# Two layer norms' normalising steps done by ScalarE from a scale and a bias, with VectorE making the bias

### What does this kernel compute?

```python
def _layernorm(x, axis=-1, eps=1e-05):
    m = jnp.mean(x, axis=axis, keepdims=True)
    v = jnp.var(x, axis=axis, keepdims=True)
    return (x - m) / jnp.sqrt(v + eps)
...
x = L0_attn_hidden_states                       # (8, 512, 128)
h = _layernorm(x, axis=-1) * (1 + ca) + sa      # sa, ca, ga, sb, cb, gb: (8, 1, 128)
x = x + ga * _L0_attn_ref(h, ...)   # projections, conv, softplus, scan over 512 tokens of
                                    # 256 x 16 states, readout, gate, output projection
h = _layernorm(x, axis=-1) * (1 + cb) + sb
x = x + gb * _L0_ffn_ref(h, ...)    # router softmax, top 2, gelu(h @ w1 + b1) @ w2 of 9 experts
return x
```

### What does the change do?

In both norms ScalarE computes x * rstd + shift as one Identity activation per tile, with scale and bias per partition. VectorE computes shift = -mean * rstd for the four tiles in one instruction of 128x4 elements, where the normalising steps stood. ScalarE runs `x1hat` just before `h2_rows`, and `xhat` after the logarithm (`softplus_log`) and before the decays of unit 10 and on.

```diff
@@ -114,6 +114,7 @@
         bn = sb("bn", [P, NT, 6])
         mean_var = sb("mean_var", [P, 2, NT, 2])
         rstd = sb("rstd", [P, 2, NT])
+        shift = sb("shift", [P, 2, NT])
         router_stats = sb("router_stats", [P, 2 * NT + 1])
         rmax, rsum = router_stats[:, 0:NT], router_stats[:, NT:2 * NT]
         pace = router_stats[:, 2 * NT:2 * NT + 1]
@@ -181,6 +182,8 @@
         stats_done = sem("stats_done")
         rstd_eps = sem("rstd_eps")
         rstd_done = sem("rstd_done")
+        shift_done = sem("shift_done")
+        shift2_done = sem("shift2_done")
         xhat_done = sem("xhat_done")
         xT_done = sem("xT_done")
         h_done = sem("h_done")
@@ -766,6 +769,23 @@
                                                 scale=a_neg[:, q, k:k + 1])
                 last.then_inc(decay_done, 1)
 
+            def xhat(n):
+                act.wait_ge(shift_done, n.i + 1)
+                for t in range(NT):
+                    last = nc.scalar.activation(x_sb[:, t, :], x_sb[:, t, :], ACT.Identity,
+                                                scale=rstd[:, 0, t:t + 1], bias=shift[:, 0, t:t + 1])
+                last.then_inc(xhat_done, 1)
+
+            def x1hat(a):
+                x1_tile = residual_tile(a)
+                act.wait_ge(shift2_done, a.i + 1)
+                if not (isinstance(a.i, int) and a.i == 0):
+                    act.wait_ge(out_stored, 16 * a.i)
+                for t in range(NT):
+                    last = nc.scalar.activation(xhat2[:, t, :], x1_tile[:, t, :], ACT.Identity,
+                                                scale=rstd[:, 1, t:t + 1], bias=shift[:, 1, t:t + 1])
+                last.then_inc(xhat2_done, 1)
+
             def h_rows(n):
                 act.wait_ge(xT_done, n.i + 1)
                 if not (isinstance(n.i, int) and n.i == 0):
@@ -901,6 +921,7 @@
                     softplus_exp(n)
                 if a:
                     load_exp_table(a)
+                    x1hat(a)
                     h2_rows(a)
                 if b:
                     decays(b, AHEAD)
@@ -917,6 +938,8 @@
                     weights_out(a)
                 if n:
                     softplus_log(n)
+                if m:
+                    xhat(m)
                 if b:
                     for u in range(AHEAD + 4, UN):
                         decays(b, u)
@@ -1000,13 +1023,12 @@
                     last = nc.vector.bn_aggr(mean_var[:, 0, t, :], bn[:, t, :])
                 last.then_inc(stats_done, 1)
 
-            def xhat(n):
-                dve.wait_ge(rstd_done, n.i + 1)
-                for t in range(NT):
-                    last = nc.vector.tensor_scalar(x_sb[:, t, :], x_sb[:, t, :],
-                                                   mean_var[:, 0, t, 0:1], rstd[:, 0, t:t + 1],
-                                                   ALU.subtract, ALU.mult)
-                last.then_inc(xhat_done, 1)
+            def make_shift(which, ready, done, b):
+                dve.wait_ge(ready, b.i + 1)
+                nc.vector.scalar_tensor_tensor(out=shift[:, which, :],
+                                               in0=mean_var[:, which, :, 0], scalar=-1.0,
+                                               in1=rstd[:, which, :], op0=ALU.mult,
+                                               op1=ALU.mult).then_inc(done, 1)
 
             def make_delta(n):
 
@@ -1082,17 +1104,6 @@
                 for t in range(NT):
                     last = nc.vector.bn_aggr(mean_var[:, 1, t, :], bn[:, t, :])
                 last.then_inc(stats2_done, 1)
-
-            def x1hat(a):
-                x1_tile = residual_tile(a)
-                dve.wait_ge(rstd2_done, a.i + 1)
-                if not (isinstance(a.i, int) and a.i == 0):
-                    dve.wait_ge(out_stored, 16 * a.i)
-                for t in range(NT):
-                    last = nc.vector.tensor_scalar(xhat2[:, t, :], x1_tile[:, t, :],
-                                                   mean_var[:, 1, t, 0:1], rstd[:, 1, t:t + 1],
-                                                   ALU.subtract, ALU.mult)
-                last.then_inc(xhat2_done, 1)
 
             def logits(a):
                 if isinstance(a.i, int) and a.i == 0:
@@ -1193,7 +1204,7 @@
                 if b:
                     scan(b, 3)
                 if a:
-                    x1hat(a)
+                    make_shift(1, rstd2_done, shift2_done, a)
                 if b:
                     scan_input(b, 4)
                     scan(b, 4)
@@ -1212,7 +1223,7 @@
                 if b:
                     scan(b, 6)
                 if m:
-                    xhat(m)
+                    make_shift(0, rstd_done, shift_done, m)
                 if b:
                     scan_input(b, 7)
                     scan(b, 7)
```

### Where does the old version spend its time?

One profiled execution on the slowest core, in us unless ns is written; L12 is line 12 of the kernel. 1 busy time (PEld: TensorE's weight loads), 2 busy tenths in 40 slices (PEclk: granted clock), 3 DMA queues, 4 the chain that ended last, 5 costly groups with the idle time before them and its releaser, 6 DMA issues.

```text
span 782.7 us, 9866 instructions
## 1 busy us (share of the span) xinstructions
PE 622.5 (80%) x3454; PEld 475.3 (61%) x3454; DVE 619.5 (79%) x733; ACT 429.9 (55%) x637; POOL 322.6 (41%) x172
## 2 busy tenths in 40 slices
PE   6565477898969996997969996999879856996597
PEld 4223344777456954776457953777557745695377
DVE  4198997979977998979697997979996998597302
ACT  2579434893368634884278534884479314810260
POOL 1025554435543554434353654534542545344000
PEclk9878569799869998899979997899979966997599
DMA  6403243132431333222431242222422332300000
GB/s 193 181 38 130 114 162 124 55 108 108 152 108 54 108 135 124 80 83 111 152 108 54 108 148 111 86 77 108 155 90 76 140 135 108 121 1 14 0 1 14
DMA packets 26372, 77.83 MB, mean 99 GB/s; under 512 B 2817, under 2 KB 17234, under 8 KB 18130
## 3 DMA queue, kind: packets, MB, share of 16 engines
q1 hardware_dynamic: 25842, 76.75, 27.2%
q10 hardware_dynamic: 480, 0.43, 0.2%
HBM read 74.55 MB, written 2.62 MB: 99 GB/s over the span
## 4 chain that ended last, share of the span: by engine, by line
PE 48%; DVE 25%; ACT 11%; issue 11%; POOL 3%; DMA 1%; ACTq 0%; DVEq 0%; POOLq 0%
DVE state L1054 12%; PE psum L506 8%; PE psum L479 7%; PE psum L628 5%; DVE psum L1045 4%; PE psum L596 4%; PE psum L598 3%; PE psum L597 3%; PE psum L553 3%; POOL state L405 3%; ACT h L883 2%; PE psum L532 2%; ACT decay L765 2%; PE psum L524 2%; PE psum L575 2%
## 5 line engine op out<-in xcount | busy, mean ns | idle before, releaser
L405 POOL TENSOR_TENSOR state<-state,bc 128x1024 f32<-128x1024 f32 x128 | 302.3, 2362 | 372.6 <-DVE psum L1045 372.2
L1054 DVE TENSOR_TENSOR_SCAN state<-decay,psum 128x1024 f32<-128x1024 f32 x128 | 291.7, 2279 | 9.4 <-PE psum L479 2.0
L479 PE MATMUL psum<-ident,state 128*128 128x128 f32 x1024 | 152.3, 299 | 41.9 <-POOL state L405 41.9
L765 ACT ACTIVATE decay<-delta,a_neg 128x511 f32<-128x511 f32 x256 | 162.9, 709 | 28.4 <-DVE state L1054 28.3
L479 PEld LDWEIGHTS psum<-ident,state 128*128 128x128 f32 x1024 | 132.1, 156 | 57.8 <-POOL state L405 50.9
L1045 DVE TENSOR_TENSOR psum<-bc,du 128x1024 f32<-128x1024 f32 x128 | 157.5, 1231 | 4.6 <-DVE state L1054 0.6
L628 PE MATMUL psum<-down_w,h 128*128 128x128 f32 x1024 | 127.2, 278 | 6.3 <-DVE gT_mix L1153 6.3
L628 PEld LDWEIGHTS psum<-down_w,h 128*128 128x128 f32 x1024 | 119.1, 192 | 15.9 <-DVE gT_mix L1153 9.4
L883 ACT ACTIVATE h<-psum,vec 128x512 f32<-128x512 f32 x144 | 96.8, 688 | 13.7 <-PE psum L598 12.5
L506 PE MATMUL psum<-h_sb,conv_in_wT 128*128 128x512 f32 x128 | 65.3, 661 | 18.0 <-ACT h_sb L775 15.4
L1153 DVE TENSOR_TENSOR gT_mix<-psum,w 128x512 f32<-128x512 f32 x64 | 42.6, 684 | 35.9 <-PE psum L628 26.7
(11 more groups left out here) (134 smaller groups left out, 615.3 us busy)
## 6 DMA issues: line engine op xcount, KB each, us to landing
bc<-bc_rows SPq DMA_DIRECT2D x64, 1024.0 KB, 4.7
x_sb<-_attn_hidden_states_dram SPq DMA_DIRECT2D x9, 256.0 KB, 2.8
out_dram<-out_sb SPq DMA_DIRECT2D x8, 256.0 KB, 2.4
x<-_attn_hidden_states_dram SPq DMA_DIRECT2D x7, 256.0 KB, 3.0
h<-in_L_ffn_rw_dram SPq DMA_DIRECT2D x1, 1024.0 KB
bc_rows<-rows SPq DMA_DIRECT2D x8, 64.0 KB, 2.6
h<-in_L_wmod_dram ACTq DMA_DIRECT2D x1, 384.0 KB
h<-in_L_attn_in_proj_w_dram SPq DMA_DIRECT2D x1, 256.0 KB, 4.6
```

Of the source, the lines that this page charges most:

```text
L405: pool.tensor_tensor(state[:, u % STATE_RING, :, :], state[:, u % STATE_RING, :, :], bc[:, pair % BC_RING, 1, first:first + NU, :], ALU.mu ...
L479: last = nc.tensor.matmul(Y[q][:, t * P:(t + 1) * P], state[:, u % STATE_RING, s, t * P:(t + 1) * P], ident[:, :], start=False, stop=(u in ...
L765: last = nc.scalar.activation(decay[:, r, s, 1:L], delta[:, b.p, q, 1:L], ACT.Exp, scale=a_neg[:, q, k:k + 1])
L1054: nc.vector.tensor_tensor_scan(state[:, u % STATE_RING, :, :].rearrange("p n t -> p (n t)"), decay[:, u % DECAY_RING, :, :].rearrange("p n ...
```

### How long did it take before?

| | |
|---|---|
| time, median of 3 runs (lowest to highest) | 786.83 us (786.34 to 788.0) |
| profiled execution: its time, its span | 784.51 us, 782.7 us |
| granted TensorE clock, mean | 0.877 of full speed |
| busy: TensorE, VectorE, ScalarE, GpSimd | 622.5 (80%), 619.5 (79%), 429.9 (55%), 322.6 us (41%) |
| chain that ended last: TensorE, VectorE, ScalarE, issue | 48%, 25%, 11%, 11% |
| `xhat` on VectorE (L1006), 32 instructions | 8.9 us, mean 344 ns |
| `x1hat` on VectorE (L1092), 28 + 4 instructions | 7.6 + 1.1 us, mean 335 and 342 ns |

### Did it help?

The edit cost 1.2% of the run time.

| | kernel before | kernel after |
|---|---|---|
| time, median (lowest to highest) | 786.59 us (784.54 to 788.0, 4 runs) | 796.14 us (791.67 to 799.79, 4 runs) |
| ratio, 95% interval | | 1.0121 [1.0064, 1.0178] |
| profiled execution: its time, its span | 784.51, 782.7 us | 791.67, 789.9 us |
| granted TensorE clock in it | 0.877 | 0.872 |

The change made the kernel slower by 9.5 us, or 1.2%. The profiled execution of the kernel after is its fastest, and that of before is at the low end too; they lie 7.2 us apart, so the two traces tell of 7.2 of the 9.5 us.

What follows compares the result with a forecast made beforehand. Neither VectorE (79% busy) nor TensorE (80%) bounds everywhere; the last-ending wait prices each half. Eight batches at 0.45 to 0.5 us, plus 0.3 at the start, less up to 1, give about +3.7: 790.5 us, range 788.0 to 793.0.

Steps and rivals of the forecast that it cites:

- ScalarE's price: Second norm: four ScalarE steps of 128x128 at about 0.3 us each, 1.2 to 1.4 us in all, an estimate.
- The instruction for the shift and the handover: Second norm: one small VectorE instruction of about 0.19 us, as the nearest STT, plus a handover of about 0.05 us.
- VectorE's freed 1 us: Second norm: the 1 us VectorE gets back is spent waiting for h2, which comes later than before.
- VectorE's 0.9 us per batch: First norm: VectorE saves about 0.9 us, but the saving only lengthens its wait for ScalarE's logarithm.
- seven waits of 3.9 us: First norm: VectorE's wait for ScalarE's logarithm, 27.6 us in all, right behind the norm.
- ScalarE's additional work behind the logarithm: First norm: additional 1.2 us on ScalarE, before decays needed ten microseconds later, costs nothing.
- The gain of up to 1 us in an early batch without gelus: Early batch without gelus: up to 1 us subtracted from the predicted slowdown.
- The way to the other side: VectorE's freed 1.8 us per batch counts in, say, half the batches, outweighing the chain: about 783 us; faster chance 0.07.

### Why was the prediction wrong?

The prediction was 790.5 us in a range of 788.0 to 793.0, slower; measured were 796.14 us. The direction and the place were right, the size was not.

**Main cause.** The second norm's normalising steps stand on a chain that nothing hides: residual add, norm, transposes, h2, router and up matmuls, gelus. With these steps on ScalarE the chain is 0.78 us longer per batch, and that is 6.3 of the 9.5 us: the stretch from the residual add to the start of the eviction of h2's high half grew from 56.26 to 62.54 us over eight batches, alike in both traces of the changed kernel. With the second norm's steps alone on ScalarE the kernel took 795.56 us, as slow as with both; with the first norm's alone 785.26, beside 786.05 before; with nothing moved and a ScalarE copy of 0.63 us put into the same chain 795.66, of which chain and tail explain some 7 of 9.6 us. When GpSimd made the shift, so that ScalarE no longer waited for VectorE's scan unit, the chain was 3.0 us longer instead of 6.3, and the kernel took 790.15 us beside 786.73.

**The step that failed: ScalarE's price.** The prediction put four ScalarE steps at 1.2 to 1.4 us, about 0.3 us each, drawn between an instruction of 32 columns and one of 512, and from that 0.45 to 0.5 us per batch, 3.6 to 4.0 us in all. The four took 1.65 us: 480 ns for one, 0.39 us from start to start ((1.65 - 0.48) / 3). The two instructions it drew from take at most one of scale and bias from a tile, and these steps take both. The traces show what such operands cost: a copy of 128x512 without any takes 630 ns, a decay of 128x511 with a scale per partition 709; and in the kernel before, a gelu of 128x512 from PSUM with a bias alone takes 688, the h2 eviction of the same size from PSUM with scale and bias 777. The Trainium skill, "ScalarE: Activation LUTs", section "What ACT_TABLE_LOAD costs", gives 186 ns plus 0.833 ns per column plus about 93 ns for each such operand; an estimate from that page is 479 ns for this step, and the trace agrees with 480 to 482. The instruction for the shift and the handover, priced at 0.19 + 0.05 us, were right together: ScalarE started 0.25 us after the shift did. Right too was that VectorE's freed 1 us would be spent waiting for h2: it waits 0.98 us there, where it had no wait. This price alone doesn't bring the time out: with 6.3 us in place of 3.8 the prediction's sum would be about +6.2 us, 793.0 us, the upper end of its range.

**The other step that failed: a term left out, TensorE's clock.** The prediction's sum had no term for it. It has two parts. The tail behind the last h2 is 1.1 us longer, since the granted clock is still 0.50 in a stretch where it was 0.89 before: 9 matmuls in 3 us against 13. This goes with the longer chain in every trace that has one (0.8 to 1.2 us), but not in proportion to it, and the trace with the first norm alone has 0.3 us with the chain as before, so a part can be the clock's own scatter. And the stretch from VectorE's gating to its residual add, with the dt and output projections ahead of each norm, takes 8.5, 10.2 or 11.8 us in the first six batches as the granted clock there is 1.00, 0.83 or 0.71. Over eight batches this stretch, "gate to residual", was 79.1 us in the trace of before, and 79.1 and 84.1 in two traces of the changed kernel, of which the second is the 5.2 us longer one. The Trainium skill, "TensorE: Matmul & The Clock Gate", section "What's actually happening", says that the same kernel counts a different number of matmuls at the low clock from run to run, by where the gate stands when it starts. The traces agree that the pattern changes between executions of one kernel (79.1 and 84.1 us). The sum of the second trace (796.83 us): chain +6.3, tail +1.1, gate to residual +5.0, the rest of the batches +2.1, the start up to the first gating -2.2, together 12.3 us above the traced execution of before. The chain and the tail are the 7.4 us that both traces of the changed kernel have. So of the 5.8 us between the +3.7 us of the forecast and the measured +9.5, about 2.5 are the chain's price and 1.1 the tail; the other 2.2 us are put down to the clock by the traces, not isolated by a run, and what sets its level in a batch stays open.

**The first norm, point by point.** That VectorE's 0.9 us per batch would vanish in the wait for the logarithm was right: the wait grew from 27.6 to 32.5 us. It was read as seven waits of 3.9 us; it is one of 1.1, five of 4.0 and one of 6.35 us, and the five grew by 1.0 us each. That ScalarE's additional work behind the logarithm, put at 1.2 us where four such steps take 1.65, cost nothing was right: with this half alone the ratio was 0.9989 [0.9964, 1.0014]. The gain of up to 1 us in an early batch without gelus is there: in the first batch, from scan unit 6 to unit 7, the four traces with the first norm on ScalarE take 4.03 or 4.04 us, the four with it on VectorE 4.98 or 4.99. In the whole start it can't be seen, since that scatters by more: to the first gating it is 121.6 to 123.8 us over all traces, 123.3 with the first norm alone and 121.6 with the second alone. The way to the other side, where VectorE's freed time outweighs the chain, was not taken in any batch with gelus.

**How far the delay explains the time.** Not by proportion. With the kernel before and two ScalarE copies in a row in the chain, it was 10.9 us longer, and the kernel took 787.72 us beside 786.73: in its trace the first six batches all met the full clock in the projections, 8.5 us each, and gate to residual fell from 79.1 to 71.1 us. Three of its twelve executions took 799 to 803 us; none of these was traced. So the lengthened chain is shown as the cause of 6.3 us in both traces of the full change, and the tail's 1.1 us come with it; but the clock can bring some microseconds more, or take as many back, when the length of a batch changes.

### What carries over to other kernels?

Before work moves from a busy engine to a free one, ask who waits for its result: an engine's 1 us is worth nothing if it is spent waiting at the end of the chain that was lengthened for it. Price a small ScalarE step from a row with the same number of columns and the same operands from tiles, not between two others, and look for the handover that comes with the move: let the engine that finishes first make the operand, not the one that is in the middle of a scan. Where stages differ in TensorE's granted clock, compare two kernels stretch by stretch and take a second trace of the same kernel, since the total mixes the change with the clock.

### What did the runs show of the hardware?

A copy of ScalarE in a wait of TensorE cost 9.6 us, and two of them 1.0 us. With two, TensorE was idle for 5.80 us ahead of the transposes, with one for 5.14 and before for 4.48, and of the three traces only the one with two had a granted clock of 1.00 in the projections of all the first six batches, which come tens of microseconds later. A longer gap does not have to mean less clock later on.

Nor does the idle time just ahead of the projections settle it. At the second batch's gating TensorE stood idle for 1.51 us in the kernel before, until 209.27 us, and for 1.51 us in the kernel with two copies, until 210.50. In the first the granted clock was then 0.50 from 211.50 to 217.90 us, in the second 1.00 throughout, and the same stretch took 11.83 and 8.49 us. The times of the full change spread over 791.67 to 799.79 us in four runs, those of the kernel with the shift on GpSimd over 788.68 to 791.85 in twelve, those with two copies over 784.96 to 802.54 in twelve. That shifts of about half a microsecond per batch change how much the clock's pattern varies is suggested by this, not shown.
